# Two-layer graph network on one core: the weight product is moved within the mix, behind its next run of products

## The chip, the cores and the metric

The kernel runs on one core of a Trainium2 chip. The metric is device time in microseconds (us) of one execution, from the first to the last instruction of the program on the chip; the median of several executions is given.

## What is computed

There are 8 graphs (batches) of 2048 nodes with 64 channels, and a dense adjacency matrix of 2048 x 2048 f32 for each. Two layers follow one another, each with a residual and a layer norm:

```
Ws = 0.5 * (W + swapaxes(W))            # W = adj[b]
A  = sigmoid(U @ U.T)                   # one gate for all batches, U is 2048 x 16
K  = Ws * A
d  = rsqrt(max(K.sum(-1), 1e-12))
K  = K * d[:, None] * d[None, :]
x  = layernorm(x + w_scale * (K @ x))

support = x @ weight                    # weight is 64 x 64
out     = einsum('mn,mo->no', adj[b], support) + bias
x       = layernorm(x + out)
```

## The kernel before, in words

The 2048 nodes are 16 tiles of 128. A batch goes through four stages, and the stages of neighbouring batches are interleaved on the engines in an order written out by hand:

- **Build.** K is symmetric, so only its lower triangle is made, in 40 chunks: chunk (j, g) is row tile j, up to 4 column tiles. TensorE turns the mirrored tiles (`build_chunk`, L481) and makes the gate's product (`gate_chunk`, L502), ScalarE applies the sigmoid (L740), VectorE adds (L856) and multiplies (L867) into `rows`, where adj lay. The signals are `sum_done` (after the add) and `k_done` (after the multiply). Of batch b+1, chunks 0 to 3 are built during the mix of batch b, through two banks of `ps_o`; the rest is built in the window.
- **Mix.** y = K z with z = x d. K is read by rows: `product` (L564) multiplies row tile i with half a row (512 columns) twice, 64 rows of the result to each half. Where the half row lies above the diagonal, its four tiles must first be turned by TensorE (`turn_k`, L546) and copied by ScalarE (L764) into one of 6 slots `kt` (two of them in `shared`, four in `kt_more`).
- **First norm** (`norm0`), on VectorE, in two halves.
- **Window (spread).** The raw adj is multiplied from the other side (`piece`, L617; in the last batch `last_piece`, L697). The raw adj was overwritten by K, so SyncE loads it again: `load_again` (L380), 24 transfers for a batch, in four groups, each of them released by counts of products and turned tiles (`slot_done`, `kt_ready`, `y_ready`). The six first rows of the next batch are loaded whole ahead of this (L336), the other ten during the window, each when its last product in the window has been made (`row_used`).

The result of the window is copied from `ps_o` to `ut` by ScalarE (`spread_out`, L749). **The weight product** (`times_weight`, L628) then multiplies it with the 64 x 64 weight (placed twice on the diagonal of 128 x 128): 8 matmuls, 4 for each half, back into `ps_o`. VectorE adds each half to x (`norm1_first`, L944, signal `n1_read`) and makes the second norm in one run of dependent instructions (`norm1`, L959 to L968). It signals `out_ready`, for which SyncE waits to store the batch's output (L340, 512 KB). All this belongs to batch b-1 and stands in the mix of batch b; in the mix of batch 0 there is none.

The order on all engines is that of `mix_plan()`. A step `turn` turns tiles, `rows` makes the products of some row tiles, `chunks` builds chunks of the next batch, `weight` is the weight product. ScalarE, VectorE and SyncE walk through the same plan; `weight` is a step for TensorE alone. On VectorE the add and the norm of batch b-1 stand ahead of the plan, so ahead of the adds of chunks 0 and 1 of batch b+1. On SyncE's queue stand, one behind the other: the six early rows, the store of batch b-1, the four groups of `load_again`, the ten rows of the next batch, and its x.

Two waits of TensorE matter here. Chunk 0 is turned into the bank that the weight product filled, and waits for `n1_read` of both halves. The turned tiles of chunk 2 wait for `sum_done` of chunk 1, and its gate product for `k_done` of chunk 1 (bank `ps_o` is used anew).

Of the kernel before, what the change touches and what calls it, by code (L numbers as in the profile page):

```python
# [67 lines left out]
def diagonal(i):  # L68

    return ("diagonal", i, list(range(i + 1, CHUNK * (i // CHUNK) + CHUNK)))  # L70


def above(g, i):

    return ("above", i, list(range(CHUNK * g, CHUNK * g + CHUNK)))


def mix_plan():

    def diagonals(i):
        return ("turn", [[diagonal(i), diagonal(i + 2)], [diagonal(i + 1), diagonal(i + 5)],
                         [diagonal(i + 4), diagonal(i + 6)]])

    def turn(*units):  # L90
        return ("turn", [[above(g, i)] for g, i in units])

    return [diagonals(0), turn((2, 0), (3, 0), (2, 1)), turn((3, 1), (2, 2), (3, 2)), ("spread_out",),
            ("rows", 0, [8, 9, 10, 11]), ("weight",),
            ("rows", 0, [12, 4]), ("rows", 1, [0, 1, 2]),
            turn((2, 3), (3, 3), (2, 4)), turn((3, 4), (2, 5), (3, 5)), ("chunks", [0, 1]),
            ("rows", 0, [13, 14, 15]), ("rows", 1, [3, 4, 5]),
            turn((2, 6), (3, 6), (2, 7)), turn((3, 7), (1, 0), (1, 1)), ("free", range(8, 16), 0, 8), ("chunks", [2]),
            ("rows", 0, [5]), ("rows", 1, [6, 7]), ("rows", 0, [0, 1]),
            turn((1, 2), (1, 3), (3, 8)), turn((3, 9), (3, 10), (3, 11)), ("chunks", [3]),  # L100
            ("rows", 0, [6, 7, 2, 3]), ("leave", 0),
            ("free", [4, 5, 6, 7], 0, 8), ("free", [0, 1, 2, 3], 0, 4),
            diagonals(8), ("turn_y",), ("norm", 0),
            ("rows", 1, [15, 8, 12, 13, 14]), ("free", [12, 13, 14, 15], 8, 16),
            ("rows", 1, [9, 10, 11]), ("leave", 1), ("norm", 1)]
# [27 lines left out]
def graph_layers(nc, x, adj, u, w_scale, weight, bias, out):  # L133
# [4 lines left out]
    chunks = build_chunks(T)  # L138
    NCH = len(chunks)
    plan_of_mix = mix_plan()  # L140
    entries = [entry for step in plan_of_mix if step[0] == "turn" for entry in step[1]]
    units = [unit for entry in entries for unit in entry]
# [944 lines left out]
```

## Time and profile before

| | us |
|---|---|
| median of 3 runs | 866.06 (864.64 to 870.96) |
| profiled execution, device time | 872.58 |
| span of the profiled execution | 870.7 |
| TensorE (PE) busy | 834.6 |
| VectorE (DVE) busy | 569.6 |
| ScalarE (ACT) busy | 317.7 |
| GpSimd (POOL) busy | 247.6 |
| granted TensorE clock, mean | 0.995 |

Busy times come from one profiled execution, whose span is 1.9 us shorter than its device time. The three unprofiled runs differ by up to 6.3 us among themselves. In the span, PE is TensorE's matmuls, PEld its weight loads, which run beside them; SPq is SyncE's queue, on which the transfers are issued. A matmul in f32 stands in the trace as two records of one instruction, a transpose as one.

### The profile page before, as it was taken

How to read it: one execution, taken by the hardware profiler on the slowest of the kernel's cores; microseconds unless marked ns; L12 is line 12 of the kernel's file. 1: busy time of each engine (PE TensorE's matmuls, PEld its weight loads, DVE VectorE, ACT ScalarE, POOL GpSimd, SP SyncE). 2: the span in 40 equal slices, each digit the busy share in tenths (PEclk: the TensorE clock that was granted, in tenths of full speed). 3: DMA queues.
4: the chain of work that ended last, by engine and by line, in shares of the span. 5: the costliest groups of instructions: out<-in, count | busy, mean ns of one | idle time of the engine just before them, and what ended most of it. 6: DMA issues, size and time to landing. Idle time of an engine off the chain costs nothing.

```text
span 870.7 us, 13615 instructions
## 1 busy us (share of the span) xinstructions
PE 834.6 (96%) x4904; PEld 423.1 (49%) x4904; DVE 569.6 (65%) x1548; ACT 317.7 (36%) x672; POOL 247.6 (28%) x163
## 2 busy tenths in 40 slices
PE   4899999999999999999989999999999999999996
PEld 3454445553455534555335544455445553455533
DVE  4981379646796378863778637875489646896246
ACT  4563233441334423434234332353234441444300
POOL 1520048200580007700256003740048100670000
PEclk9999999999999999999999999999999999999998
DMA  8990988659867698568965689765997759850861
GB/s 335 420 340 16 354 333 287 240 176 369 303 218 290 213 375 281 181 271 274 384 221 192 245 301 373 260 230 173 361 338 258 291 172 371 303 168 2 270 237 24
DMA packets 79841, 227.56 MB, mean 261 GB/s; under 512 B 38688, under 2 KB 38816, under 8 KB 63392
## 3 DMA queue, kind: packets, MB, share of 16 engines
q1 hardware_dynamic: 79328, 226.65, 71.8%
q8 instruction: 39, 0.64, 0.3%
q14 instruction: 26, 0.21, 0.1%
q10 hardware_dynamic: 448, 0.07, 0.0%
HBM read 222.50 MB, written 4.19 MB: 260 GB/s over the span
## 4 chain that ended last, share of the span: by engine, by line
PE 84%; DMA 10%; DVE 3%; SPq 1%; issue 1%; POOL 0%; ACT 0%; DVEq 0%
PE ps_a L564 24%; PE ps_o L617 21%; DMA rows<-in_adj 10%; PE ps_t L546 9%; PE ps_t L481 7%; PE ps_c L546 4%; PE ps_c L481 4%; PE ps_a L502 3%; PE ps_o L697 2%; PE ps_v L502 2%; PE ps_o L628 2%; PE ps_v L603 1%; PE ps_o L481 1%; PE ps_c L522 1%; SPq L336 1%; PE ps_c L510 1%
## 5 line engine op out<-in xcount | busy, mean ns | idle before, releaser
L454 POOL TENSOR_TENSOR shared<-shared,rows 128x1024 f32<-128x1024 f32 (+7 forms) x140 | 226.2, 1616 | 496.7 <-ACT shared L786 444.6
L617 PE MATMUL ps_o<-rows,xs 128*64 128x512 f32 x896 | 215.0, 606 | 1.3 <-issue 0.9
L740 ACT ACTIVATE ps_a<-ps_a 128x512 f32<-128x512 f32 (+2 forms) x188 | 89.4, 518 | 251.0 <-PE ps_a L502 251.0
L564 PE MATMUL ps_a<-rows,shared 128*64 128x512 f32 x640 | 176.4, 600 | 0.0
L856 DVE TENSOR_TENSOR rows<-rows,ps_t 128x512 f32<-128x512 f32 (+3 forms) x195 | 111.5, 608 | 29.3 <-PE ps_t L481 29.3
L481 PEld LDWEIGHTS ps_t<-ident,rows 128*128 128x128 f32 x669 | 73.1, 143 | 85.9 <-issue 57.8
L617 PEld LDWEIGHTS ps_o<-rows,xs 128*64 128x64 f32 x896 | 56.5, 137 | 111.4 <-issue 111.4
L867 DVE SCALAR_TENSOR_TENSOR rows<-rows,ps_a 128x512 f32<-128x512 f32 (+2 forms) x188 | 106.9, 604 | 2.2 <-ACT ps_a L740 0.8
L481 PE MATMUL ps_t<-ident,rows 128*128 128x128 f32 x669 | 98.5, 285 | 9.5 <-DMA rows<-in_adj 4.9
L564 PEld LDWEIGHTS ps_a<-rows,shared 128*64 128x64 f32 x640 | 50.1, 136 | 92.0 <-issue 85.2
L764 ACT COPY shared<-ps_t 128x512 f32<-128x512 f32 x64 | 34.5, 595 | 146.8 <-PE ps_t L546 146.8
L546 PE MATMUL ps_t<-ident,rows 128*128 128x128 f32 x640 | 87.8, 280 | 0.0
L546 PEld LDWEIGHTS ps_t<-ident,rows 128*128 128x128 f32 x640 | 68.3, 140 | 34.9 <-issue 31.1
L564 PE MATMUL ps_a<-kt_more,shared 128*64 128x512 f32 x256 | 82.2, 592 | 0.0
L856 DVE TENSOR_TENSOR rows<-rows,ps_o 128x128 f32<-128x128 f32 (+3 forms) x28 | 13.1, 485 | 93.1 <-PE ps_o L481 93.0
L867 DVE SCALAR_TENSOR_TENSOR rows<-rows,ps_v 128x512 f32<-128x512 f32 (+1 forms) x94 | 59.9, 638 | 11.1 <-ACT ps_v L740 10.2
L481 PE MATMUL ps_c<-ident,rows 128*128 128x128 f32 x349 | 55.7, 278 | 7.9 <-DMA rows<-in_adj 7.7
L856 DVE TENSOR_TENSOR rows<-rows,ps_c 128x512 f32<-128x512 f32 (+1 forms) x88 | 55.7, 633 | 6.0 <-PE ps_c L481 5.9
L925 DVE TENSOR_TENSOR square<-ps_v,d_out 128x512 f32<-128x512 f32 x16 | 11.1, 692 | 70.3 <-PE ps_v L603 70.3
L740 ACT ACTIVATE ps_v<-ps_v 128x512 f32<-128x512 f32 (+1 forms) x94 | 52.2, 555 | 9.6 <-PE ps_v L502 9.5
L502 PE MATMUL ps_a<-u_right,u_left 128*128 128x512 bf16 (+2 forms) x188 | 51.7, 356 | 0.3 <-DVE rows L867 0.2
L546 PE MATMUL ps_c<-ident,rows 128*128 128x128 f32 x320 | 50.1, 279 | 0.0
(126 smaller groups left out, 846.5 us busy)
## 6 DMA issues: line engine op xcount, KB each, us to landing
rows<-in_adj SPq DMA_DIRECT2D x128, 1024.0 KB, 7.0
rows<-in_adj SPq DMA_DIRECT2D x128, 512.0 KB, 7.8
rows<-in_adj SPq DMA_DIRECT2D x64, 256.0 KB, 9.0
xs<-in_x SPq DMA_DIRECT2D x8, 512.0 KB, 6.8
out<-xs SPq DMA_DIRECT2D x7, 512.0 KB, 3.8
out<-xs SPq DMA_DIRECT2D x2, 128.0 KB, 2.1
out<-xs SPq DMA_DIRECT2D x4, 64.0 KB, 1.7
rows<-in_L_gnn_U SPq DMA_DIRECT2D x1, 128.0 KB, 2.2
```

The costliest lines, as they stand in the source:

```text
L454: pool.tensor_tensor(acc, acc, rows[:, place(j, par), lo * P:hi * P], ALU.add).then_inc(acc_step, 1)
L481: last = pe.transpose(into[:, k * P:(k + 1) * P], rows[:, place(i, par), j * P:(j + 1) * P], ident[:, :])
L502: pe.matmul(gated(b, c), u_left[:, j * P:(j + 1) * P], u_right[:, g * CW:g * CW + w], start=True, stop=True).then_inc(gate_ready, 1)
L546: last = pe.transpose(turn_banks[e % 3][:, lane * P:(lane + 1) * P], rows[:, place(j, par), i * P:(i + 1) * P], ident[:, :])
L564: product = pe.matmul(ps_a[C * half:C * half + C, phase, :], z[:, i], moving, start=first, stop=True, skip_group_check=True)
L617: last = pe.matmul(ps_o[C * q:C * q + C, h, :], xs[:, par, m, :], rows[:, place(m, par), g * CW:(g + 1) * CW], start=(m == spread_order[0] ...
L628: last = pe.matmul(ps_o[:, h, k * P:(k + 1) * P], ut[:, h, k * P:(k + 1) * P], weight2[:, :], start=True, stop=True, skip_group_check=True)
L697: last = pe.matmul(last_banks[n][C * q:C * q + C, 0:(hi - lo) * P], xs[:, 1, m, :], rows[:, place(m, 1), g * CW + lo * P:g * CW + hi * P], ...
L740: act.activation(gated(b, c), gated(b, c), ACT.Sigmoid).then_inc(gate_done, 1)
L764: act.copy(to, turn_banks[e % 3][:, lane:lane + w]).then_inc(kt_done, 1)
L856: dve.tensor_tensor(k, k, banked(turn_banks, b, c), ALU.add).then_inc(sum_done, 1)
L867: dve.scalar_tensor_tensor(k, k, 1.0, gated(b, c), ALU.mult, ALU.mult, accum_out=row_sums[:, j, g:g + 1]).then_inc(k_done, 1)
```

## The change

The step `weight` is moved in `mix_plan()` from behind the first four row tiles of the mix to behind the first nine, directly ahead of the next run of turned tiles and of chunks 0 and 1. The two runs of products that stood around it become one. Nothing else is changed: the row tiles, the turned tiles, the slots and the other engines' programs keep their order.

```diff
             turn((3, 1), (2, 2), (3, 2)), ("spread_out",),
-            ("rows", 0, [8, 9, 10, 11]), ("weight",),
-            ("rows", 0, [12, 4]), ("rows", 1, [0, 1, 2]),
-            turn((2, 3), (3, 3), (2, 4)), turn((3, 4), (2, 5), (3, 5)), ("chunks", [0, 1]),
+            ("rows", 0, [8, 9, 10, 11, 12, 4]), ("rows", 1, [0, 1, 2]),
+            ("weight",), turn((2, 3), (3, 3), (2, 4)), turn((3, 4), (2, 5), (3, 5)), ("chunks", [0, 1]),
```

TensorE's order in the mix of batch 1, from the last turned tiles of the build to the gate products of chunks 0 and 1 of batch 2 (`ps_a<-` are products of the mix). Before:

```order
L546 MATMUL ps_c<-ident,rows 128x128 x4
L564 MATMUL ps_a<-rows,shared 64x512 x8
L628 MATMUL ps_o<-weight,ut 128x128 x8
L564 MATMUL ps_a<-rows,shared 64x512 x4
L564 MATMUL ps_a<-shared 64x512 x2
L564 MATMUL ps_a<-kt_more,shared 64x512 x4
L546 MATMUL ps_t<-ident,rows 128x128 x8
L546 MATMUL ps_c<-ident,rows 128x128 x4
L546 MATMUL ps_t<-ident,rows 128x128 x8
L546 MATMUL ps_c<-ident,rows 128x128 x4
L481 MATMUL ps_o<-ident,rows 128x128 x3
```

The same place after the change (the file is one line shorter, so each line number is one less):

```order
L545 MATMUL ps_c<-ident,rows 128x128 x4
L563 MATMUL ps_a<-rows,shared 64x512 x12
L563 MATMUL ps_a<-shared 64x512 x2
L563 MATMUL ps_a<-kt_more,shared 64x512 x4
L627 MATMUL ps_o<-weight,ut 128x128 x8
L545 MATMUL ps_t<-ident,rows 128x128 x8
L545 MATMUL ps_c<-ident,rows 128x128 x4
L545 MATMUL ps_t<-ident,rows 128x128 x8
L545 MATMUL ps_c<-ident,rows 128x128 x4
L480 MATMUL ps_o<-ident,rows 128x128 x3
```

The 8 weight matmuls now stand behind 18 products instead of 8, and turned tiles follow them instead of products. The same holds in the mixes of batches 1 to 7.

TensorE's order with its waits in the mix of batch 1, at the turned tiles of chunks 0 and 1 and their gate products, which is where VectorE's work behind the weight product is first waited for. Before:

```order
L546 MATMUL ps_c<-ident,rows 128x128 x3
L481 MATMUL ps_o<-ident,rows 128x128 [waits n1_read,adj_in0]
L481 MATMUL ps_o<-ident,rows 128x128 [waits adj_in1]
L481 MATMUL ps_o<-ident,rows 128x128
L502 MATMUL ps_o<-u_right,u_left 128x128
L502 MATMUL ps_o<-u_right,u_left 128x256
```

This piece is the same after the change but for its distance: 24 turned tiles stand between it and the weight product, where there were 10 products and 24 turned tiles.

SyncE's queue in the same mix: the store of batch 0, and behind it three of the four groups of reloads. It is the same in both kernels:

```order
L340 DMA out<-xs 128x16x64
L380 DMA rows<-in_adj 128x1024 x12
L380 DMA rows<-in_adj 128x512 x4
L380 DMA rows<-in_adj 128x1024 x4
```

## Rows read from the trace of the kernel before

**Rows 1.** The page: the chain that ended last, share of the span by engine.

```profile
PE 84%; DMA 10%; DVE 3%; SPq 1%; issue 1%; POOL 0%; ACT 0%; DVEq 0%
```

**Rows 2.** Timeline of PE, mix of batch 1: start, length, instructions merged.

```profile
166.18 3.65 PE L564 MATMUL ps_a<-rows,shared 128*64 128x512 f32 x16
169.76 2.05 PE L628 MATMUL ps_o<-weight,ut 128*128 128x128 f32 x16
171.74 1.94 PE L564 MATMUL ps_a<-rows,shared 128*64 128x512 f32 x8
173.51 1.03 PE L564 MATMUL ps_a<-shared 128*64 128x512 f32 x4
174.37 1.89 PE L564 MATMUL ps_a<-kt_more,shared 128*64 128x512 f32 x8
176.19 1.09 PE L546 MATMUL ps_t<-ident,rows 128*128 128x128 f32 x8
177.12 0.60 PE L546 MATMUL ps_c<-ident,rows 128*128 128x128 f32 x4
177.55 1.11 PE L546 MATMUL ps_t<-ident,rows 128*128 128x128 f32 x8
...
178.99 0.49 PE L481 MATMUL ps_o<-ident,rows 128*128 128x128 f32 x3
```

**Rows 3.** Line L628, all mixes: duration ns min/median/max, first and last start.

```profile
L628 PE MATMUL ps_o<-weight,ut x112: 275/275/377, 169.8 to 793.9; 128*128 128x128 f32 x112
```

**Rows 4.** Timeline of DVE, batch 1: the add and norm behind the weight product.

```profile
171.03 0.69 DVE L944 TENSOR_TENSOR xs<-xs,ps_o 128x512 f32<-128x512 f32 x1 [4.09 <-PE ps_o L628]
171.92 0.69 DVE L944 TENSOR_TENSOR xs<-xs,ps_o 128x512 f32<-128x512 f32 x1 [0.21 <-PE ps_o L628]
...
183.24 0.08 DVE L867 DVE_READ_ACCUMULATOR rows<-rows,ps_o 128x1 f32 x1
...
208.22 0.69 DVE L934 SCALAR_TENSOR_TENSOR xs<-xs,n_inv 128x512 f32<-128x512 f32 x1
```

**Rows 5.** Timeline of PE: chunk 2's gate product, and the window's first pieces.

```profile
188.01 0.33 PE L502 MATMUL ps_o<-u_right,u_left 128*128 128x384 bf16 x1
...
209.02 1.94 PE L617 MATMUL ps_o<-rows,xs 128*64 128x512 f32 x8 [0.19 <-DVE xs L934]
```

**Rows 6.** Timeline of SyncE's queue, batch 1: the store, then the reloads.

```profile
182.28 0.40 SPq L340 DMA_DIRECT2D out<-xs  x1
187.87 22.79 SPq L380 DMA_DIRECT2D rows<-in_adj  x24
```

**Rows 7.** Windows of batch 1: stretch, its length, PEclk, DMA share, GB/s.

```profile
183.00:185.50 2.50, 1.00 0.85 195
188.50:191.50 3.00, 1.00 0.75 202
191.50:200.00 8.50, 1.00 1.00 385
200.00:203.50 3.50, 1.00 0.87 266
```

**Rows 8.** Single DMA issues at 187.8, 200.0 and 820.7 us: KB, us to landing.

```profile
rows<-in_adj SPq DMA_DIRECT2D x1, 512.0 KB, 4.4
...
rows<-in_adj SPq DMA_DIRECT2D x1, 512.0 KB, 4.2
...
rows<-in_adj SPq DMA_DIRECT2D x1, 512.0 KB, 7.0
```

**Rows 9.** Waits of PE, 213 to 783 us, then from 790 us: total, times, longest.

```profile
PE ps_c L481 <- DMA rows<-in_adj: 6.3, 7, 2.2
...
PE ps_o L697 <- DMA rows<-in_adj: 1.2, 2, 1.0
```

**Rows 10.** Timeline of ACT: the copies behind those into the slots.

```profile
166.81 1.18 ACT L749 COPY ut<-ps_o 128x512 f32<-128x512 f32 x2
```

**Rows 11.** Waits of SyncE's queue, 187 to 195 us: what released the reloads.

```profile
SPq L380 <- PE ps_c L546: 5.1, 1, 5.1
```

## The prediction

> **What bounds the kernel now.** I read the page's totals and chain first. PE is busy for 834.6 of 870.7 us and makes 84% of the chain that ended last, DMA 10% [rows 1]: a saving counts where PE walks on without waiting, and can be lost where PE waits for a transfer. The timeline of PE through the mix shows the first kind. From 166.18 on, products, weight product, products and turned tiles follow one another without idle time [rows 2]. The list of PE's waits shows the second kind: in the windows of batches 1 to 6 PE stood 7 times, 6.3 us in all, ahead of turned tiles of a row of the next batch whose load had not landed, and in the last batch twice, 1.2 us, for reloads [rows 9]. So every batch has a place where transfers set the pace, and the question is whether they start earlier or later along with PE. The reader should look for three clocks: PE's in the mix, VectorE's behind the weight product, and the queue's.
>
> **PE: what the crossings cost.** No matmul is added or removed; what changes is what stands beside what. I take a pitch from inside runs: 4 records of products start 0.86 us apart (173.51 to 174.37), so 0.215 each; 4 turned tiles take 0.43 (177.12 to 177.55), 0.108 each [rows 2]. What the starts need beyond this is the cost of crossing.
> - Into the weight: 166.18 to 169.76 is 3.58 for 16 records, 3.44 by pitch: 0.14. The first weight matmul lasts 377 ns instead of 275 [rows 3], another 0.10.
> - The weight stretch, 169.76 to 171.74, is 1.98 for 16 records. Its pitch has no row, the turned tiles' 0.108 is the nearest; 0.112 (a weight load of live data behind each) would do too. That is 1.73 to 1.79, so 0.19 to 0.25 over, of which 0.10 is the slow first one: leaving costs 0.09 to 0.15. The products behind it need 1.77 for 8, 0.05 over.
> - Products to turned tiles: 174.37 to 176.19 is 1.82 for 8, 0.10 over, and the first 8 tiles take 0.93 for 0.86, 0.07 over.
>
> Now there are three crossings: 0.24 in, 0.14 to 0.20 out, 0.17 to the turned tiles, 0.55 to 0.61. After, products to weight (0.24) stays, and weight to turned tiles is new. No row shows it. Nearest below are turned tiles behind turned tiles, which follow at pitch: 0. Above, it costs what products to turned tiles does: 0.17. A gain beyond the sum of two crossings is excluded, since the matmuls are the same. I take 0.02, because the weight product and a turned tile are both 128 x 128 with a stationary operand of 128 columns and products are 64 wide; the saving is then 0.29 to 0.35 and at least 0.14. **I take 0.29 for each of 7 mixes: 2.0 us.**
>
> The Trainium skill, "TensorEngine Tiling (Array Packing)", section "Key Properties", says that changing the tiling mode drains the engine, which changing the tile does not. By that rule weight to turned tiles costs nothing, and the sum would be 2.1 to 2.5 us. The trace agrees so far, with 0.17 at products to turned tiles.
>
> **VectorE: 4.3 us later.** The weight product starts behind 20 more records: 166.18 + 36 x 0.215 + 0.14 = 174.06 instead of 169.76, that is +4.30. ScalarE's copies to `ut` end at 166.81 + 1.18 = 167.99 [rows 10], so it waits for them neither now nor then. VectorE's add and norm wait for nothing else (it stood 4.09 us for it [rows 4]), so all of it moves by 4.30. Who waits for that?
> - Chunk 0's turned tiles wait for the second add. It ends at 171.92 + 0.69 + 4.30 = 176.91; the tiles come at 178.99 - 0.29 = 178.70 [rows 2, 4]. Free by 1.8 us.
> - Chunk 2's gate product waits for the multiply of chunk 1. That ends at 183.24 + 0.08 = 183.32 [rows 4], after: 187.62. From such an end to a waiting matmul it takes 209.02 - (208.22 + 0.69) = 0.11 [rows 4, 5], so 187.73. PE gets there at 188.01 - 0.29 = 187.72 [rows 5]. **The 4.8 us of slack are used up to the last hundredth.** Between 0.01 and, if the weight load is no longer hidden behind a matmul, 0.16; I take 0.05, nearer the first since the wait itself is 0.01. In 6 mixes (the last has no chunks) 0.3 us.
> - Behind PE there, its later products and turned tiles wait too, so these 0.05 are paid by all.
>
> The products with turned tiles run some 2 us sooner than now, the first at about 173.51 - 2.1 = 171.4. ScalarE fills their slots ahead of its copies to `ut`, so before 167 [rows 10]: this costs nothing, and the slots come free sooner, not later.
>
> **The queue: the store moves up to the reloads.** This is the dear part. The store of batch b-1 is issued at 182.28, in a hole of the DMA engines, and fills them to 0.85 from 183.0 to 185.5 at only 195 GB/s (488 of its 524 KB). The reloads are issued at 187.87 [rows 6, 7], when PE's turned tiles release them [rows 11]; so they follow PE, and come 0.3 earlier. After, the store is issued at 186.58, its issue of 0.40 is over at 186.98, before 187.58: SyncE isn't late. But its data move from about 187.3 to 189.9, and the reloads' first data, which came at 188.5 [rows 7], would come at 188.2. The two overlap by up to 1.7 us.
> - If the reloads stand behind the store with all of it, the chain of transfers ends 1.7 - 0.3 = 1.4 later than now.
> - But the first 3 us of the reloads ran at 202 GB/s where the next 8.5 ran at 385 [rows 7]. This start cost 3.0 x (1 - 202/385) = 1.4 us of transfer. If it happens while the store is moving, nothing is lost, and they end 0.3 earlier or even.
>
> I take the middle, **+0.55 on the first group**. Then the second group: its first transfer landed after 4.2 us, as the very first one did after 4.4 [rows 8], so it met a queue that had run nearly empty, and the 3.5 us around it ran at 266 GB/s: 3.5 x (1 - 266/385) = 1.1 us of reserve. A push of 0.55 ends in this reserve, and from there the transfers follow PE again. In the last batch the second group's first one took 7.0 us [rows 8]: no reserve shows there, and the push goes on to PE, which waits there for reloads now [rows 9].
>
> **Sum.** 6 mixes keep 0.29 - 0.05 = 0.24: -1.44. The last mix gains 0.29, but its reloads end 0.55 later and PE waits for them: +0.55 net. Together -0.9 us. On the profiled execution's own time this is 872.58 - 0.9 = 871.7; on the median, to which an unprofiled measurement compares and which is 6.52 lower, 866.06 - 0.9 = **865.2 us**. The three runs before spread over 6.3 us, seven times as much; about 1% is what a measurement of this kernel tells from no change.
>
> **Rivals.**
> 1. *The store pushes the reloads, and PE waits for it (slower).* Place: the first of the ten whole rows of the next batch that PE stands for in each window. Price: with the full 1.4 and a reserve of 0.7 (half to two thirds of 1.1 in use), 6 x 0.7 + 1.4 = 5.6 slower, 871.7; with no reserve at all 7 x 1.4 = 9.8, 875.9. It decides from where the push exceeds the reserve, 0.3 to 1.1. For it: PE stood seven times in six windows for such loads [rows 9], so there is hardly slack behind the reserve. Against: the slow start would have to be paid twice.
>
> The Trainium skill, "DMA: Bandwidth & Descriptors", section "Queues, rings and completion order", says that on each DMA engine descriptors are taken in ring order, yet data descriptors carry no barrier, and a later one may finish its write before an earlier one. The first half speaks for this rival, the second for a store that hides the reloads' start; no row here shows a store with reloads right behind it.
>
> 2. *Nothing is gained (no change).* Weight to turned tiles costs as much as the old crossing, 0.17, and chunk 2's gate loses 0.16 by its unhidden weight load: 0.14 - 0.16 is 0 for each mix, and with +0.55 in the last 866.6. For it: the gate's slack is gone to the hundredth, and each further tenth that VectorE comes late costs PE a tenth, 0.6 in all. Against: the second add and the norm are a chain of fixed lengths.
> 3. *All is gained.* The reloads follow PE and the last batch too keeps 0.3: 7 x 0.35 = 2.4, 863.6.
>
> **Chances.** Forecast 0.40 (864.5 to 866), rival 3 0.12, rival 2 0.20, rival 1 0.28, of which 0.03 is beyond 874.7. The range leaves out the end of rival 1 and half of what the runs' own spread puts on either side: 862.0 to 871.8. Faster by over 1% (under 857.4) no case reaches: 0.01. Slower by over 1% (over 874.7): 0.03. Same: 0.96.
>
> **What would show it.** In batch 1: one run of 36 product records, the weight at about 174.05, turned tiles at 175.9 without a longer first one; VectorE's first add at about 175.3 and its last accumulator read of chunk 1 ending about 187.6; the gate of chunk 2 with a wait of hundredths, from VectorE. The store issued at about 186.6. For the forecast, the second group's first reload lands after 4 to 5 us; for rival 1 after 5.5 or more, and PE's waits for loads grow from 6.3 us to over 9. I am wrong if VectorE has other work ahead of the norm, if the transfers before the store's new place are not over by then, or if waits in the windows change by jitter of loads alone: one of them was 2.2 us long [rows 9], more than my whole sum.

## The result: 0.43% slower

| | before | after |
|---|---|---|
| median of 16 runs, us | 868.61 (864.64 to 872.62) | 871.92 (869.35 to 879.74) |
| profiled execution, device time, us | 872.58 | 874.54 |
| its span, us | 870.7 | 872.6 |

The ratio is 1.0043, 95% interval 1.0026 to 1.0061: 3.7 us more. The forecast was 0.9 us less, with a range up to 871.8. The more runs of the kernel before have also moved its median, from 866.06 to 868.61, so the ratio is the number to go by: on the 866.06 of the forecast it gives 869.8, inside the range, but on the wrong side of the old time and 4.6 us above the 865.2.

**PE in the mix did what was forecast.** Timeline of PE in the changed kernel, mix of batch 1 (start, length, instructions merged; line numbers are one less than before):

```profile
166.09 5.37 PE L563 MATMUL ps_a<-rows,shared 128*64 128x512 f32 x24
171.29 1.03 PE L563 MATMUL ps_a<-shared 128*64 128x512 f32 x4
172.15 1.89 PE L563 MATMUL ps_a<-kt_more,shared 128*64 128x512 f32 x8
173.96 2.05 PE L627 MATMUL ps_o<-weight,ut 128*128 128x128 f32 x16
175.85 1.04 PE L545 MATMUL ps_t<-ident,rows 128*128 128x128 f32 x8
176.73 0.60 PE L545 MATMUL ps_c<-ident,rows 128*128 128x128 f32 x4
...
178.60 0.49 PE L480 MATMUL ps_o<-ident,rows 128*128 128x128 f32 x3
```

From the first product to the weight product it is 7.87 us (forecast 7.88), to the turned tiles 9.76 instead of 10.01, to chunk 0's 12.51 instead of 12.81 [rows 2]. That is 0.30 saved. The weight stretch now takes 1.89 for 1.98, and the first 8 turned tiles 0.88 for 0.93: leaving towards turned tiles costs nothing that shows.

**VectorE moved as forecast, and its slack at chunk 2 is used up but not overdrawn.** Timeline of DVE, same mix, and chunk 2's gate product on PE:

```profile
175.23 0.69 DVE L943 TENSOR_TENSOR xs<-xs,ps_o 128x512 f32<-128x512 f32 x1 [8.39 <-PE ps_o L627]
176.12 0.69 DVE L943 TENSOR_TENSOR xs<-xs,ps_o 128x512 f32<-128x512 f32 x1 [0.21 <-PE ps_o L627]
...
187.44 0.08 DVE L866 DVE_READ_ACCUMULATOR rows<-rows,ps_o 128x1 f32 x1
...
187.62 0.33 PE L501 MATMUL ps_o<-u_right,u_left 128*128 128x384 bf16 x1
```

The last accumulator read ends at 187.52 and the gate product starts 0.10 later. From the first product it starts at 21.53 us, 0.30 less than the 21.83 of before [rows 2, 5], so it lost nothing.

**The transfers.** Timeline of SyncE's queue after, then its DMA windows (stretch, length, PEclk, DMA share, GB/s), then the landing of the first transfer of the first and of the second group of reloads (KB, us):

```profile
186.47 0.40 SPq L339 DMA_DIRECT2D out<-xs  x1
187.48 22.78 SPq L379 DMA_DIRECT2D rows<-in_adj  x24
```

```profile
187.00:190.00 3.00, 1.00 0.82 180
190.00:192.50 2.50, 1.00 0.98 230
192.50:201.00 8.50, 1.00 1.00 399
201.00:204.50 3.50, 1.00 0.87 266
```

```profile
rows<-in_adj SPq DMA_DIRECT2D x1, 512.0 KB, 5.9
...
rows<-in_adj SPq DMA_DIRECT2D x1, 512.0 KB, 6.0
```

The store is issued 1.01 us ahead of the reloads, where it was 5.59 [rows 6]. The first reload lands after 5.9 us, not 4.4, and the second group's first after 6.0, not 4.2 [rows 8]. The packets in the trace show how the two meet. Before, the reloads' first packet starts 0.96 us after their issue. After, the store's packets run from 187.44 to 190.10 and the reloads' first one starts at 189.96, 2.48 us after their issue: it stands behind the store with nearly all of it. The slow start comes on top, since only then do the reloads run 2.5 us at 230 GB/s.

What the reader should see in the windows is the last line: for 3.5 us the transfers run at 266 GB/s, as before [rows 7], but from 201 on and not from 200. The slow stretch has moved with the transfers, though the second group is issued 0.39 us sooner. The prediction had read it as a queue that had run nearly empty. The eighth reload, the last of the first group, is issued at 191.85 in the kernel before, and its landing (KB, us) says otherwise:

```profile
rows<-in_adj SPq DMA_DIRECT2D x1, 512.0 KB, 10.9
```

It landed at 202.8, 2.7 us after the second group's first transfer had been issued at 200.05. So the queue was not empty there before the change either.

**PE's waits for loads** grew. After, 213 to 790 us (total, times, longest), then from 795 us:

```profile
PE ps_c L480 <- DMA rows<-in_adj: 9.2, 12, 1.3
PE ps_o L616 <- DMA rows<-in_adj: 1.4, 2, 0.9
PE ps_t L480 <- DMA rows<-in_adj: 0.9, 1, 0.9
...
PE ps_o L696 <- DMA rows<-in_adj: 1.0, 2, 0.8
```

That is 11.5 us in the six windows, where it was 6.3 [rows 9]: 5.2 us more. Less 6 x 0.30 saved, 3.4 us are left, and the time grew by 3.7. This is one execution of each, and the waits scatter: the kernels below whose store stays clear of the reloads have 3.7 to 6.4 us of them, the two with the store right ahead of them 11.5 and 11.3.

The spans of the two profiled executions differ by only 1.9 us. The rest lies in the clock of the kernel before. In batch 3 its TensorE stood 2.19 us for a load until 448.62, and then the granted clock was half (1.2 instead of 2.4 GHz) for 3.4 us (stretch, length, PE busy, PEclk, DMA share, GB/s):

```profile
449.20:452.60 3.40, 3.40 (x10) 0.50 0.03 14
```

PE was busy for 104.0 us from that batch's weight product to the next one, and for 102.0 to 102.2 in the other five batches: some 1.8 us are the clock's. After the change no wait was longer than 1.3 us and the clock didn't fall there. So the 872.58 is a high time for this kernel, and it is no measure of the change.

### The profile page after: what moved, and what is told of

It reads as the page before. It is cut to its first block, busy times and chain, and to the rows that moved or that the text cites. A ratio compares the mean times of both kernels' runs of the same rounds, so it can differ in the third digit from the quotient of the medians.

```text
span 872.6 us, 13615 instructions
## 1 busy us (share of the span) xinstructions
PE 832.3 (95%) x4904; PEld 423.2 (48%) x4904; DVE 570.4 (65%) x1548; ACT 317.7 (36%) x672; POOL 247.7 (28%) x163
## 4 chain that ended last, share of the span: by engine, by line
PE 79%; DMA 15%; DVE 4%; SPq 1%; issue 1%; POOL 0%; ACT 0%; DVEq 0%
PE ps_a L563 21%; PE ps_o L616 20%; DMA rows<-in_adj 15%; PE ps_t L545 9%; PE ps_t L480 7%; PE ps_c L545 4%; PE ps_c L480 4%; PE ps_a L501 3%; PE ps_o L696 2%; PE ps_v L501 2%; PE ps_o L627 2%; PE ps_o L480 1%; PE ps_c L521 1%; SPq L335 1%; PE ps_v L602 1%
## 5 line engine op out<-in xcount | busy, mean ns | idle before, releaser
L480 PEld LDWEIGHTS ps_t<-ident,rows 128*128 128x128 f32 x669 | 73.1, 143 | 87.0 <-issue 54.4
```

The lines of the kernel that those rows point to most:

```text
L480: last = pe.transpose(into[:, k * P:(k + 1) * P], rows[:, place(i, par), j * P:(j + 1) * P], ident[:, :])
```

## The experiments

Theory 1 is that the store's bytes, now in front of the reloads, push them, and PE with them. Theory 2 is that the weight product's place itself costs, through VectorE or its neighbours. Each kernel is timed against the kernel before on the same chip. This table is worked out from the single landings in the traces, as means over mixes 1 to 6, in us from the mix's first product; the landing of the first reload is from its own issue. Single mixes of one kernel scatter, after the change by 1.4 us in the eighth landing and 1.7 in the last, so a difference of two means of six is good to some 0.3:

| kernel | store issued | reloads issued | first reload lands after | 8th landed | last of 24 landed | ratio (95% interval) |
|---|---|---|---|---|---|---|
| before | 16.1 | 21.7 | 4.5 | 36.3 | 54.0 | 1 |
| after | 20.4 | 21.4 | 6.0 | 37.0 | 54.4 | 1.0043 (1.0026 to 1.0061) |
| store held (e1) | 20.7 | 21.7 | 6.2 | 37.5 | 54.9 | 1.0088 (1.0057 to 1.0119) |
| store held less (e9) | 19.4 | 21.7 | 4.7 | 36.4 | 54.2 | 1.0009 (0.9985 to 1.0033) |
| after, late store (e2) | 75.5 | 21.4 | 4.5 | 35.8 | 53.8 | 1.0000 (0.998 to 1.002) |
| before, late store (e3) | 75.8 | 21.7 | 4.5 | 36.4 | 53.9 | 1.0036 (1.0012 to 1.006) |
| after, small store (e5) | 20.4 | 21.4 | 4.4 | 35.9 | 53.8 | 0.9974 (0.9955 to 0.9993) |
| before, small store (e6) | 16.1 | 21.7 | 4.3 | 36.8 | 54.3 | 0.9996 (0.9977 to 1.0016) |
| weight in the middle (e7) | 17.8 | 21.7 | 4.5 | 36.3 | 53.7 | 0.9995 (0.9977 to 1.0012) |

### Only the store is held (e1)

```diff
                 if spread_before:
+                    sp.wait_ge(kt_ready, NE * b + 19)
                     store(b - 1, 1 - par)
```

> The kernel before, its weight product where it was; SyncE alone waits before the store of batch b-1 until 19 groups of the mix have been turned, so that the store is issued at about +20.7 us from the mix's first product (+16.1 before, +20.4 after the change) and 1.0 us ahead of the reloads, as after the change. Theory 1, the store's data push the reloads: the first reload lands 5.9 us or more after its issue instead of 4.4, the last of the 24 reloads lands 0.5 to 1.0 us later from the mix's first product, PE's waits for loads grow by 4 to 5 us over the run, and the time is 0.4 to 0.7% over before (ratio 1.004 to 1.007), more than after the change since no crossing is saved. Theory 2, the weight product's later place costs through VectorE (norm and chunks 0 to 2): nothing of it is in this kernel, ratio 0.999 to 1.001.

Ratio 1.0088 (1.0057 to 1.0119), median 874.79 us for 866.92. No instruction of PE, VectorE or ScalarE is moved, and the kernel is slower than the changed one. Its queue, and its waits from 213 to 790 us:

```profile
186.40 0.40 SPq L340 DMA_DIRECT2D out<-xs  x1
187.38 22.79 SPq L381 DMA_DIRECT2D rows<-in_adj  x24
```

```profile
PE ps_c L482 <- DMA rows<-in_adj: 8.3, 11, 1.4
PE ps_t L482 <- DMA rows<-in_adj: 1.9, 4, 0.9
PE ps_o L618 <- DMA rows<-in_adj: 1.1, 2, 0.7
```

11.3 us of waits, as after the change. So the store's delay alone costs at full size, 7.6 us by the ratio; it was a little over what I had expected. Theory 2 had 1.000 here: it is not needed for a loss of this size. Whether the weight product's place costs something besides, the small stores below tell.

### Held less (e9)

The edit is shown against e1.

```diff
-                    sp.wait_ge(kt_ready, NE * b + 19)
+                    sp.wait_ge(kt_ready, NE * b + 16)
```

> The kernel before, its store held on SyncE's queue until 16 instead of 19 groups have been turned: issued at about +19.4 us from the mix's first product instead of +20.7. Its data end at about +22.9, half a microsecond behind the reloads' first data (+22.4), where the store held to +20.7 overlapped by 1.8 and moved the first reload's landing from 4.5 to 6.2 us, the eighth's by 1.2 us and the last one's by 0.9. If the push goes with the overlap, the first reload lands after 4.7 to 5.0 us, the last reload moves by 0.1 to 0.4, and the ratio is 1.000 to 1.003. If any neighbourhood of store and reloads costs the whole push, the first reload lands after 6 us and the ratio is 1.007 to 1.010. If there is a reserve that takes in small pushes whole, the last reload does not move at all (0.1 or less).

Ratio 1.0009 (0.9985 to 1.0033). The first reload of batch 1 landed after 4.5 us, 4.7 in the mean. The last one moved by 0.2 us, within the 53.7 to 54.3 that the kernels without a push show, so the trace cannot tell a small push from none. What is shown is the other half: it is not the neighbourhood, it is the store's 2.5 us of data standing where the reloads' first data would. Here the store's last packet ends 0.2 us after the reloads' first one starts, which is 0.96 us after their issue as before; in e1 that first one starts 2.48 us after its issue. Between an issue 2.3 us ahead of the reloads and one 1.0 us ahead lies nearly all of the cost; nothing between them was run.

### The store's bytes are taken away (e5 and e6)

```diff
-                sp.dma_start(out_tiles[b], xs[:, par]).then_inc(stored, 16)
+                sp.dma_start(out_tiles[b][:, 0:1], xs[:, par, 0:1]).then_inc(stored, 16)
```

> The changed kernel, but the store of batches 0 to 6 writes only the first of the 16 node tiles (32 KB instead of 512 KB), so 15 of 16 tiles of the output of those batches are left out. It is issued at the same time as after the change, and in front of the reloads. Theory 1, the bytes of the store push the reloads: the push is gone, the first reload lands after 4.4 to 4.7 us, and the saving of 0.30 us in each of 7 mixes is left: 2.1 us under the same kernel without the change (next run), ratio to before 0.996 to 0.999. Rival, it is the issue of the store or its wait on SyncE's queue just ahead of the reloads that costs, not its bytes: 1.003 to 1.005 as after the change.

> The same cut of the store in the kernel before. Theory 1: the store stood in a hole of the DMA engines, its bytes cost nothing there, ratio 0.999 to 1.001, and the run before this one is faster than this one by 0.2 to 0.3%. If this one too is faster than before by over 0.2%, the store cost something in its hole already.

With the change 0.9974 (0.9955 to 0.9993), without it 0.9996 (0.9977 to 1.0016). The quotient is 0.9978, 1.9 us, where the trace has 7 x 0.30 = 2.1; as the two intervals overlap, the 2.1 of the trace is the firmer number. The queue of the changed kernel with the small store, and its first reload:

```profile
185.97 0.35 SPq L339 DMA_DIRECT2D out<-xs  x1
186.98 22.78 SPq L379 DMA_DIRECT2D rows<-in_adj  x24
```

```profile
rows<-in_adj SPq DMA_DIRECT2D x1, 512.0 KB, 4.4
```

The order on the queue and the distance of 1.01 us are those of the changed kernel; only the bytes are gone, and with them the push. Theory 2 and the rival of this run, by both of which the loss of the changed kernel would have stayed, fall. So the change is worth 0.2% by itself, and the store's bytes turn it by 0.7% (1.0043 - 0.9974), some 6 us. Whether it is the bytes or the number of the store's packets (2048 of 256 bytes) was not separated: the small store has a sixteenth of both.

### The store late in the window (e2 and e3)

```diff
                 for n in range(sum(step[0] == "next" for step in loads_behind), T - EARLY):
                     load_next(b, t, par, n)
+                    if spread_before and n == 7:
+                        store(b - 1, 1 - par)
```

(The call ahead of the reloads goes; in the last batch the store stands behind the last reload.)

> The changed kernel with the store of batch b-1 moved on SyncE's queue from ahead of the reloads to behind the eighth of the ten row loads of the window (in the last batch behind the last reload). Theory 1, the store's data push the reloads: what is left is the saving on PE, 0.30 us in each of 7 mixes, so 2.1 us less than before, ratio 0.997 to 0.999, with the first reload landing after 4.4 us. Theory 2, the place of the weight product itself costs: ratio 1.003 to 1.005 as after the change.

> The kernel before with the store moved in the same way. Both theories: the store stood in a hole of the DMA engines and stands in another now, ratio 0.999 to 1.001. If the store's new place costs or gives something by itself, it shows here, and the run before this one is to be read against it: theory 1 has that one faster than this one by 0.2 to 0.3%, theory 2 slower by 0.3 to 0.5%.

1.0000 (0.998 to 1.002) with the change and 1.0036 (1.0012 to 1.006) without it. I had expected 0.997 to 0.999 and 0.999 to 1.001, so both missed by some 0.2% upward; between them the change is faster by 0.36%, which is theory 1's sign and a little more than its size. The late place costs by itself. The profiled execution of the second kernel (868.9 us) has waits for a row of the next batch that the kernel before did not have, as here in batch 1's window:

```profile
252.33 0.66 PE L483 MATMUL ps_t<-ident,rows 128*128 128x128 f32 x4 [0.50 <-DMA rows<-in_adj]
```

There is a second one of 0.98 us in batch 6's. They stand behind the row load that is issued next after the store. But all waits for loads of this execution, from 213 to 783 us, are 5.7 us, no more than the 6.3 of before [rows 9]. So why the late place costs 0.36% stays open, and only the comparison of these two kernels with each other counts here.

### The weight product in the middle (e7)

```diff
-            ("rows", 0, [8, 9, 10, 11]), ("weight",),
-            ("rows", 0, [12, 4]), ("rows", 1, [0, 1, 2]),
+            ("rows", 0, [8, 9, 10, 11, 12, 4]), ("weight",), ("rows", 1, [0, 1, 2]),
```

> The weight product stands behind six row tiles instead of four (before) or nine (change), still among products, so no crossing is saved. The store is issued 1.7 us later than before, at about +17.8 us from the mix's first product, its data end at about +21.4, 1.1 us ahead of the reloads' first. Theory 1: no overlap, no push, first reload lands after 4.4 us, ratio 0.999 to 1.001. Rival, every delay of the store or of VectorE's norm costs in proportion: +4.3 us gave +0.43% and 0.2% of saving on top of that were lost, so 1.7 us would give 1.002 to 1.003.

0.9995 (0.9977 to 1.0012). VectorE's norm and the store 1.7 us later cost nothing that shows, and the rival's 1.002 to 1.003 is excluded: as far as these runs go the delay is free until the store's data meet the reloads.

### The weight product moved the other way (e4 and e8)

```diff
-    return [diagonals(0), turn((2, 0), (3, 0), (2, 1)), turn((3, 1), (2, 2), (3, 2)), ("spread_out",),
-            ("rows", 0, [8, 9, 10, 11]), ("weight",),
-            ("rows", 0, [12, 4]), ("rows", 1, [0, 1, 2]),
+    return [diagonals(0), turn((2, 0), (3, 0), (2, 1)), ("spread_out",), turn((3, 1), (2, 2), (3, 2)), ("weight",),
+            ("rows", 0, [8, 9, 10, 11, 12, 4]), ("rows", 1, [0, 1, 2]),
```

> The opposite move: the weight product stands ahead of the nine row tiles, directly behind the turned tiles, and ScalarE's copies for it one group of turned tiles earlier. The runs of products are joined as in the change, and turned tiles stand beside the weight product too, but the store is issued some 3 us earlier than before instead of 4.3 later. Theory 1: the crossings save 0.25 to 0.35 us in each mix and the store stays in its hole, ratio 0.997 to 0.999, first reload landing after 4.4 us. Theory 2, joining the runs or the neighbourhood of weight product and turned tiles costs: 1.002 to 1.005. A third way: ScalarE's copies hold up PE at the turned tiles or at the weight product by more than 0.3 us a mix, then 1.000 or more.

0.9986 (0.9967 to 1.0004), median 866.16 us for 866.92: theory 1's size, but not told from no change. Its first reload landed after 4.5 us in the mean, and the 1.002 to 1.005 of theory 2 is excluded. The last kernel goes one step further. The weight product stands between two groups of turned tiles, and ScalarE copies its input before the column sums:

```diff
-    return [diagonals(0), turn((2, 0), (3, 0), (2, 1)), turn((3, 1), (2, 2), (3, 2)), ("spread_out",),
-            ("rows", 0, [8, 9, 10, 11]), ("weight",),
-            ("rows", 0, [12, 4]), ("rows", 1, [0, 1, 2]),
+    return [diagonals(0), turn((2, 0), (3, 0), (2, 1)), ("weight",), turn((3, 1), (2, 2), (3, 2)),
+            ("rows", 0, [8, 9, 10, 11, 12, 4]), ("rows", 1, [0, 1, 2]),
...
                         clear_sums()
+                if b > 0:
+                    spread_out(b - 1)
                 degrees(b)
```

> The weight product stands between the two groups of turned tiles ahead of the first products, and ScalarE copies its input right behind the last sigmoid of the build, where it stands idle for 2.6 us, ahead of the column sums. The store is issued some 5 us earlier than before. Theory 1 and the crossings: both crossings between products and weight product are gone (0.61 of crossings become 0.17 + 0.10), 0.34 us in each of 7 mixes, 2.4 us, and no push: ratio 0.996 to 0.998. Rival: the first products come 2 us later behind the weight product and so do the reloads' release and everything behind them, and something in the window that does not follow gives part of it back: 0.999 to 1.001, as the kernel with the weight product ahead of the products did (0.9986).

0.9957 (0.9936 to 0.9977), median 863.97 us for 867.78: 3.7 us faster than before, and faster than the changed kernel by twice that. Its timelines of PE, ACT and SyncE's queue:

```profile
161.17 1.09 PE L545 MATMUL ps_t<-ident,rows 128*128 128x128 f32 x8
...
163.88 0.66 PE L545 MATMUL ps_c<-ident,rows 128*128 128x128 f32 x4
164.37 1.95 PE L627 MATMUL ps_o<-weight,ut 128*128 128x128 f32 x16
166.16 1.04 PE L545 MATMUL ps_t<-ident,rows 128*128 128x128 f32 x8
167.03 0.60 PE L545 MATMUL ps_c<-ident,rows 128*128 128x128 f32 x4
167.56 5.37 PE L563 MATMUL ps_a<-rows,shared 128*64 128x512 f32 x24
...
178.24 0.49 PE L480 MATMUL ps_o<-ident,rows 128*128 128x128 f32 x3
```

```profile
159.44 1.07 ACT L748 COPY ut<-ps_o 128x512 f32<-128x512 f32 x2 [0.75 <-PE ps_o L616]
161.31 0.58 ACT L743 COPY sums<-ps_c 128x512 f32<-128x512 f32 x1 [0.80 <-PE ps_c L509]
```

```profile
177.79 0.40 SPq L339 DMA_DIRECT2D out<-xs  x1
```

The weight stretch is 1.79 us here, between turned tiles on both sides, where it was 1.98 with products on both sides, and none of its matmuls is longer than 275 ns: no crossing shows. ScalarE's copies fill its idle time. The store is issued over 9 us ahead of the reloads. The same stretch of work in the kernel before, from the turned tiles to chunk 0's [rows 2], begins with

```profile
161.42 1.09 PE L546 MATMUL ps_t<-ident,rows 128*128 128x128 f32 x8
```

and takes 178.99 - 161.42 = 17.57 us, here 178.24 - 161.17 = 17.07: 0.50 for each mix, 3.5 in seven, where 0.34 and 2.4 had been expected. The 3.7 us by the medians carry an interval of 2.0 to 5.6, so both sizes lie in it. Of the 0.16 beyond the expectation 0.10 is in the last eight `ps_t` tiles ahead of the products, which now start over 0.87 us (166.16 to 167.03) and started over 0.97 before; why those took longer was not tried.

## Why the prediction was wrong

- **PE's crossings: right.** 0.30 us for each mix; 0.29 had been taken, and the two kernels with the small store give 1.9 us for the forecast 2.0, within their noise. That weight product to turned tiles costs nothing had been an unshown value between 0 and 0.17; after the change it reads 0 (1.89 us for 16 records at 0.112 and the slow first one). The rule of the Trainium skill, "TensorEngine Tiling (Array Packing)", section "Key Properties", that a change of the tiling mode drains the engine and a change of the tile does not, agrees with it. (By the prediction's own terms the sum under that rule is 7 x 0.31 to 0.37, 2.2 to 2.6 us, not 2.1 to 2.5.)
- **VectorE 4.3 us later and free: right.** It reached chunk 2 with nothing in hand, and the 0.05 set aside for each mix wasn't needed. The slack named there, 4.8 us, is 4.3 by its own rows: 188.01 - 0.29 - 183.32 - 0.11, which is what the 4.30 used up.
- **The store issued 1.0 us ahead of the reloads: right,** and that its data stand for up to 1.7 us where the reloads' would be as well.
- **The step that failed is the reserve.** The prediction said of the push that it "ends in this reserve", the 1.1 us ahead of the second group, read from a short landing and from 3.5 us at 266 GB/s. The low rate was taken for a queue that had run nearly empty, but the trace of the kernel before already has the eighth reload in the queue there until 202.8. After the change the slow stretch comes 1 us later at the same 266 GB/s. From the eighth landing to the ninth it is 2.3 us in the mean before and 2.7 after, where the landings next to them are 1.3 to 1.5 apart: the gap does not shrink when the queue is late, so it is no reserve. The push at the eighth reload was 1.0 us relative to PE (37.0 - 36.3 + 0.30), the last reload was still 0.76 behind (54.4 - 54.0 + 0.30, before rounding), and with the store held and PE unmoved 1.2 and 0.9. Against the small store, where PE runs as after the change, it is 1.1 and 0.6. So the queue gives back some 0.2 to 0.5 us, not 1.1, and what is left reaches PE. What lies behind the low rate at the start of a group was not tried.
- **The push itself was taken too small:** 0.55 from the middle between 1.4 and nothing. On the same footing the first reload landed 1.2 us later (27.4 for 26.2 from the first product) and the eighth 0.7, the latter not told from 0.55 by six mixes. The "nothing" rested on the reloads' slow start happening while the store moves; it didn't, it came behind the store (230 GB/s for 2.5 us after 190.0).
- **Rival 1 was the case,** with 5.6 us slower; measured 3.7. It had been given 0.28. Its reserve of 0.7 was no better shown than the forecast's, and that its sum comes near is in part luck. Its argument, that behind the reserve there is hardly slack because PE stands for loads in most windows, is borne out by the waits of 11.5 us for 6.3. Where the store is late, PE's own gain of 0.30 should go the same way, since PE comes sooner to a place where it waits longer; this is argued, no run separates it. The rule of the Trainium skill, "DMA: Bandwidth & Descriptors", section "Queues, rings and completion order", that descriptors are taken in ring order, is what these runs look like: the reloads' first packet started 1.5 us later from its issue, just as the store's last ones ended, and the first reload's landing moved by the same 1.5. That a later descriptor may finish earlier did not help here.
- **The last mix: wrong, with little weight.** A push of 0.55 through to PE was forecast there. Its waits for reloads are 1.0 us after the change and were 1.2 [rows 9]: no push shows there, though its first reload landed after 6.7 us instead of 4.4.
- **The range** ended at 871.8 and the measured median is 871.92. Rival 1's own middle was 871.7, so an upper end at that rival's middle was too tight for a case with a chance of 0.28.

## What to carry to other kernels

A step that is moved by a few microseconds moves everything that is issued behind it, and the transfer at the end of that chain was here worth about three times the engine time that the move saved. Before taking a dip in the transfer rate for slack, one should look up when the transfers ahead of it landed; that was in the trace before anything was changed. A profiled execution can be a slow one of its kernel, and its own time should not be set against a median before its clock has been looked at. And where a small operation has to break a run of another shape, it was here cheapest next to operations of its own shape, at an end of the run where its own results come sooner.

## What was not expected of the hardware

- The reloads ran at 202 to 230 GB/s for their first 2.5 to 3 us, with a store just ahead of them or with nothing, and at 385 to 399 later; near the second group's start the rate fell to 266 GB/s for 3.5 us both before and after the change, with the first group's last transfers still queued in both.
- A store of 512 KB issued 2.3 us ahead of the loads cost 0.09% (not told from nothing), one issued 1.0 us ahead 0.88%. Its packets take 2.5 us.
- After a wait of 2.19 us in a window the granted clock of TensorE was half for 3.4 us, from 449.2 to 452.6, and that batch's matmuls took 1.8 us more. The one other kernel here with a wait of 2 us (e4, 2.00 us until 444.19) shows the same from 444.5 to 447.9.
- The same 16 records of the weight product take 1.98 us from their start to the next run's between products, 1.89 with products ahead and turned tiles behind, and 1.79 between turned tiles.
